# Gated delta-rule attention with two FFNs on Trainium2: the norm of k as a diagonal of k times k, and the squares of q added to those of the output on POOL

## The chip, the cores and the metric

One Trainium2 chip, 8 cores; each core computes one of 8 batch elements with a program of its own data and no communication. The time of a run is the device time of the slowest core in microseconds, and the figure used is the median of several runs. Engines: PE is TensorE, DVE is VectorE, ACT is ScalarE, POOL is GpSimd, SP is SyncE.

## The reference

Per batch element, x is 256 tokens x 256 features, all float32. The attention has 32 heads of 128:

```
h = rmsnorm(x) * norm1_w
q, k, v = silu(short_conv(h @ wq|wk|wv))        # 4 taps, per channel
g = -exp(A_log) * softplus(h @ f_a @ f_b + dt_bias);  beta = sigmoid(h @ b_w)
q = q * rsqrt(sum(q*q) + 1e-6) / sqrt(128);  k = k * rsqrt(sum(k*k) + 1e-6)
for each token: S = S*exp(g); S += beta * k (v - k S); o = q S
og = o * sigmoid(h @ g_a @ g_b);  og *= rsqrt(mean(og*og) + 1e-6)
x1 = x + (og * onorm_w) @ wo;   x1 = x1 + ffn(rmsnorm(x1));  x = layernorm(x + x1)
x = layernorm(x + ternary_ffn(x))
```

The kernel never normalizes q. The factor of q cancels in the last norm but for its epsilon, so instead of q's norm the sum of its squares, times 4 * 128 * 1e-6, is added to the mean of the squares of the unnormalized output.

## The kernel before, in words

The heads are worked on in 16 pairs (STEPS). Features lie on the 128 partitions and 2 heads x 256 tokens are the 512 columns, in CH = 4 chunks of 128 tokens. For each chunk the recurrence is turned into a triangular system, whose matrix and inverse grow over 7 levels (blocks of 1, 2, 4 ... 64 tokens). At each level PE multiplies k by k and by q (`pairs_level`), DVE and POOL multiply `kq` and `ksuf` by the decays of the other half block (`level_kq`, `level`), and the inverse is doubled (`inverse_p`, `inverse_xt`). Levels 0 to 4 work on diagonal blocks of 32 (`low`, `X_low`), 5 and 6 on larger ones (`high`, `X`).

Each engine has a list written out by hand, a function `slot(t)` that is run for t up to 18. It interleaves the pairs: f = t + 1 (projections, convolution taps), m = t (`sums`, norms, level 0), b = t - 1 (the levels), o = t - 2 (last inverse level, states, outputs) and l = t - 3 (norm of the output and the product with wo). Engines take their instructions strictly in this order and meet through semaphores. POOL's and ACT's slot t reach over into PE's slots t - 1, t and t + 1. Where t % 4 = 2 (3 of the slots) the decays of the next four pairs are computed as well: `decay_projection` on PE, `decay_exp`, `decay_ln`, `decays` on ACT, `decay_x`, `decay_exp1`, `decay_soft` on DVE. DMAs, all issued by SP, bring the weights of pairs ahead.

The lines that the change touches: ACT writes `ksuf` and `q_silu` (SiLU, L842), then squares both into `prods` (L849, L850). PE's `sums(m)` puts the 32x32 diagonal blocks of k^T q into bank MB[1] (L406) and, with `prods` as weights and a tile of ones, the sums of squares of k and q (L412). DVE's `norms(m)` takes them out: `sk` (L1125), `sq_eps` (L1126), the masked diagonal (L1127), then `rk` and `gamma`. POOL's `key_norms` (L1419) takes the square root of `sk` (`rho`), which DVE's `scaled_v` multiplies with the turned v into `r_tok` (L1142). v stands in the bank into which PE's `turn_k` (L547) writes next, so `turn_k` waits for `r_ready`, and PE's level 1 behind it waits for POOL's level 0 of `ksuf` (L1391). For the output, DVE's `gated_output` writes `z_T`, ACT squares it into `z_sq` (L957, signal `ssq_ready`), PE's `z_sums` (L603) sums it, DVE's `output_squares` (L1246) adds `sq_eps`, and POOL's `output_norms` (L1413) takes the power. POOL's list before:

```
def slot(t, front, middle, back, outp, last, ahead):
    b, o, l = t - 1, t - 2, t - 3
    ...
    if outp:
        level(6, o)
    if back:
        key_norms(b)
        level(0, b)
        level(1, b)
    if last:
        output_norms(l)
```

## Time and profile before

| | |
|---|---|
| median of 3 runs | 556.41 us (553.51 to 559.49) |
| the profiled execution | 553.41 us, of it the span of the slowest core, 6: 551.6 us |
| spans of the 8 cores | 540.9 to 551.6 us |
| mean granted TensorE clock of a core | 0.912 to 0.956 |
| busy on core 6: PE, DVE, ACT, POOL | 494.4, 385.8, 295.7, 233.7 us |

The span is first to last instruction of a core; 1.8 us lie outside it. Rows of the timeline merge instructions of one kind that follow each other. A matmul of float32 shows as two records. The brackets at the end of a row give the idle time of the engine before it and what released it. PEclk is the granted clock as a share of 2.4 GHz. All times of rows are from core 6.

### The profile page before, as it was taken

What the parts mean: (1) busy time and instruction counts of PE and PEld (TensorE: products, weight loads), DVE (VectorE), ACT (ScalarE), POOL (GpSimd) and SP (SyncE); (2) the same over time, 40 slices, a digit from 0 to 9 for tenths busy, and PEclk for the clock granted to TensorE, in tenths of its full rate; (3) what the DMA queues carried; (4) which work ended last, traced back from release to release, by engine and by line L of the source; (5) the groups of instructions that cost most, each with busy time, mean ns of one, the idle gap of its engine ahead of it and who ended that gap; (6) DMA issues with size and microseconds to landing.
All of it is one profiled execution on the core that took longest, in us unless ns stands there. A gap on an engine that the chain in (4) does not pass through costs nothing. (4 is left out here: it accounts for less than half of the span.)

```text
span 551.6 us, 26179 instructions; the slowest of 8 cores (540.9 to 551.6 us)
## 1 busy us (share of the span) xinstructions
PE 494.4 (90%) x11158; PEld 405.2 (73%) x11158; DVE 385.8 (70%) x1026; ACT 295.7 (54%) x751; POOL 233.7 (42%) x320
## 2 busy tenths in 40 slices
PE   6967999898989998999988989998998998889995
PEld 6755777677767866887877767877786877778883
DVE  1877669897868798778886988886789655133324
ACT  3733556974637569556564787564556442521010
POOL 3053354455464644555645445546365563110000
PEclk9978789999999999799999999999799988898887
DMA  7983011121212111212120211121100000000000
GB/s 213 301 260 102 6 48 41 31 71 32 72 29 87 48 39 31 71 32 71 32 88 25 61 31 60 33 61 32 60 14 22 24 2 4 2 1 1 0 1 19
DMA packets 23395, 29.79 MB, mean 54 GB/s; under 512 B 4656, under 2 KB 15856, under 8 KB 23280
## 3 DMA queue, kind: packets, MB, share of 16 engines
q1 hardware_dynamic: 23280, 28.11, 17.1%
q8 instruction: 89, 1.46, 1.1%
q14 instruction: 26, 0.21, 0.1%
HBM read 27.84 MB, written 0.26 MB: 51 GB/s over the span
## 5 line engine op out<-in xcount | busy, mean ns | idle before, releaser
L1391 POOL TENSOR_TENSOR ksuf<-ksuf,totals 128x256 f32<-128x256 f32 x96 | 68.5, 713 | 168.7 <-PE bank L442 93.4
L1108 DVE SCALAR_TENSOR_TENSOR conv<-bank,conv_all,conv 128x253 f32<-128x253 f32 (+2 forms) x288 | 124.7, 474 | 8.5 <-issue 0.4
L391 PE MATMUL bank<-hT,w_qkv 128*128 128x256 f32 x384 | 101.4, 411 | 0.0
L391 PEld LDWEIGHTS bank<-hT,w_qkv 128*128 128x128 f32 x384 | 73.7, 202 | 11.1
L1155 DVE TENSOR_TENSOR kq<-kq,totals 128x512 f32<-128x512 f32 x96 | 71.2, 742 | 15.2 <-PE bank L446 15.0
L826 ACT ACTIVATE conv<-bank,conv_all 128x256 f32<-128x256 f32 x96 | 40.0, 470 | 39.7 <-PE bank L391 39.2
L442 PE MATMUL bank<-kq,ksuf 128*32 128x32 f32 x2560 | 38.5, 200 | 8.4 <-ACT high L910 4.7
L871 ACT ACTIVATE X_low<-bank 128x64 f32<-128x64 f32 x64 | 14.3, 224 | 58.1 <-PE bank L515 56.3
L515 PE MATMUL bank<-X_low,IP_low 32*32 32x16 f32 x2048 | 30.6, 181 | 12.6 <-issue 7.6
L442 PEld LDWEIGHTS bank<-kq,ksuf 128*32 128x32 f32 x2560 | 29.4, 112 | 16.1 <-issue 13.2
L92 PE MATMUL bank<-ident 128*128 128x128 f32 x178 | 31.4, 325 | 8.1 <-DMA ident<-in_identity 3.8
L1391 POOL TENSOR_TENSOR ksuf<-ksuf,decay 128x256 f32<-128x256 f32 x16 | 19.6, 1228 | 44.2 <-DVE kq L1155 41.8
L515 PEld LDWEIGHTS bank<-X_low,IP_low 32*32 32x32 f32 x2048 | 24.3, 108 | 18.7 <-issue 13.0
L1174 DVE COPY_PREDICATED low<-masks_low,bank 128x128 f32<-128x128 int32 x80 | 27.6, 345 | 14.1 <-PE bank L442 13.9
L1394 POOL TENSOR_TENSOR totals<-totals 128x128 f32<-128x128 f32 (+4 forms) x80 | 36.3, 453 | 0.0
L473 PE MATMUL bank<-X_low,low 32*32 32x16 f32 x2048 | 29.8, 183 | 6.8 <-DVE X_low L1213 5.1
L615 PE MATMUL bank<-w_on,z_T 128*128 128x256 f32 x128 | 34.5, 392 | 1.5 <-issue 1.5
L473 PEld LDWEIGHTS bank<-X_low,low 32*32 32x32 f32 x2048 | 23.6, 110 | 16.0 <-issue 12.5
L92 PEld LDWEIGHTS bank<-ident 128*128 128x128 f32 x178 | 27.5, 229 | 10.4 <-DMA ident<-in_identity 3.8
L1223 DVE SCALAR_TENSOR_TENSOR y_sb<-bank,f_norm,y_sb 128x256 f32<-128x256 f32 x64 | 27.9, 478 | 7.6 <-PE bank L615 6.1
L1213 DVE STREAM_TRANSPOSE X_low<-X_low 128x128 f32<-128x128 f32 x64 | 19.7, 307 | 14.1 <-ACT X_low L871 13.6
L1400 POOL TENSOR_TENSOR kq<-ksuf,decay 128x512 f32<-128x512 f32 x16 | 20.4, 1272 | 19.6 <-ACT ksuf L842 19.6
(162 smaller groups left out, 1028.1 us busy)
## 6 DMA issues: line engine op xcount, KB each, us to landing
w_qkv<-in_w_qkv SPq DMA_DIRECT2D x48, 256.0 KB, 3.7
w_o<-in_wo SPq DMA_DIRECT2D x16, 256.0 KB, 2.7
w<-in_w SPq DMA_DIRECT2D x3, 1024.0 KB, 11.0
g_b<-in_g_b SPq DMA_DIRECT2D x16, 128.0 KB, 2.2
f_b<-in_f_b SPq DMA_DIRECT2D x13, 128.0 KB, 3.6
gate_T<-in_gate SPq DMA_DIRECT2D x1, 704.0 KB, 12.2
up_T<-in_up SPq DMA_DIRECT2D x1, 704.0 KB, 10.8
down_T<-in_down SPq DMA_DIRECT2D x1, 640.0 KB, 10.9
```

The source lines that it names most:

```text
L92: pe.matmul(into[:, 0:P], ident[:, :], ident[:, :], start=True, stop=True)
L391: mm = pe.matmul(projected(i, s)[:, e * S:(e + 1) * S], w_qkv[:, s % 2, i, k, e * HD:(e + 1) * HD], hT[:, k, :], start=(k == 0), stop=(k = ...
L442: mm = pe.matmul(ab_view(l)[c:c + BLK, :, n, :], block_cols(ksuf[:, s % 2, :], n, c // BLK), halves_of_two(kq[:, j, :, n * P + c:n * P + c ...
L473: mm = pe.matmul(PB[rows, n * HB:(n + 1) * HB], low[rows, l, n * BLK:(n + 1) * BLK], halves(X_low[rows, s % 2, 0, n * BLK:(n + 1) * BLK], ...
L515: mm = pe.matmul(XTB[rows, n * HB:(n + 1) * HB], IP_low[rows, l - 1, n * BLK:(n + 1) * BLK], halves(X_low[rows, s % 2, 1, n * BLK:(n + 1) ...
L615: mm = pe.matmul(MB[1][:, n * D:(n + 1) * D], z_T[:, chunk(2 * i + n)], w_on[:, i, :], start=True, stop=True)
L826: op = act.activation(conv[:, i, e * S:(e + 1) * S], projected(i, s)[:, e * S:(e + 1) * S], ACT.Copy, scale=conv_all[:, i, head, TAPS - 1: ...
L1108: op = dve.scalar_tensor_tensor(out=acc, in0=projected(i, s)[:, e * S:(e + 1) * S - back], scalar=conv_all[:, i, head, TAPS - 1 - back:TAP ...
L1155: dve.tensor_tensor(view, view, tot.unsqueeze(1).unsqueeze(3).to_broadcast([P, 2, r, m]), ALU.mult).then_inc(kq_up, 1)
L1223: op = dve.scalar_tensor_tensor(out=y, in0=MB[1][:, n * D:(n + 1) * D], scalar=f_norm[:, 2 * i + n:2 * i + n + 1], in1=y, op0=ALU.mult, op ...
L1391: pool.tensor_tensor(view, view, right.unsqueeze(2).to_broadcast([P, right.shape[1], m]), ALU.mult).then_inc(ks_up, 1)
L1394: pool.tensor_tensor(total(s, l + 1), tot[:, :, 0], tot[:, :, 1], ALU.mult).then_inc(total_up, 1)
```

## The change

ACT squares only q, into a new tile `q_sq` of four buffers, scaled so that it can be added to the squares of the output. PE's `sums` multiplies the diagonal blocks of `ksuf` with `ksuf` and `q_silu` side by side, 64 columns in one matmul in place of 32; the matmuls with `prods` as weights are gone. DVE masks the k-k block with the identity and reduces it along the free axis to get `sk`. `q_silu` has two buffers. A new POOL step, `add_q_squares(l)`, adds `q_sq` to `z_sq` and signals `zq_ready`, for which PE's `z_sums` now waits; it stands in POOL's slot between `level(6, o)` and `key_norms(b)`. DVE's `output_squares` adds a constant in place of `sq_eps`.

```diff
 GAP = 8
-QK = 2 * CH * GAP
+Q_PART = 2 * 128 * EPS ** 0.5
 FFN_LOADS = 12
...
     conv = sb("conv", [P, 3, COLS])
-    ksuf = sb("ksuf", [P, 2, COLS])
-    q_silu = sb("q_silu", [P, COLS])
+    ksuf_q = sb("ksuf_q", [P, 2, 2, COLS])
+    ksuf, q_silu = ksuf_q[:, 0, :, :], ksuf_q[:, 1, :, :]
     v_silu = sb("v_silu", [P, COLS])
     kq = sb("kq", [P, 4, 2, COLS])
-    prods = sb("prods", [P, 2, COLS])
     totals = sb("totals", [P, COLS])
...
     rho = sb("rho", [P, CH])
-    sq_eps = sb("sq_eps", [P, 4, CH])
+    kk_eps = sb("kk_eps", [P, CH, BLK])
     X = sb("X", [P, 2, 2, CH * P])
...
     z_sq = sb("z_sq", [P, COLS])
+    q_sq = sb("q_sq", [P, 4, COLS])
     w_on = sb("w_on", [P, 2, D])
...
     ks0_mm, r1_ready, u1_mm, u1_ready = sem("ks0_mm"), sem("r1_ready"), sem("u1_mm"), sem("u1_ready")
-    o_mm, z_ready, ssq_ready = sem("o_mm"), sem("z_ready"), sem("ssq_ready")
+    o_mm, z_ready, ssq_ready, zq_ready = sem("o_mm"), sem("z_ready"), sem("ssq_ready"), sem("zq_ready")
...
         return AB[:, 0:2 * n * i].rearrange("p (k n i) -> p k n i", k=2, n=n)
+    def diagonals():
+        return MB[1][:, 0:2 * CH * BLK].rearrange("p (k n i) -> p k n i", k=2, n=CH)
...
                     pe.wait_ge(const_set, 3)
-                pe.wait_ge(squares_ready, s + 1)
+                pe.wait_ge(silu_ready[0], s + 1)
+                pe.wait_ge(silu_ready[1], s + 1)
                 need(pe, y_added, 2 * (s - 2))
                     for b, rows in enumerate(blocks):
-                        c = QK + n * BLK
-                        pe.matmul(MB[1][rows, c:c + BLK], block_cols(ksuf[:, s % 2, :], n, b),
-                                  block_cols(q_silu, n, b), start=True, stop=True)
-                for n in range(CH):
-                    for a in range(2):
-                        for r in (0, HALF):
-                            c = GAP * (CH * a + n)
-                            mm = pe.matmul(MB[1][r:r + HALF, c:c + GAP], prods[:, a, n * P + r:n * P + r + HALF], ones[:, :],
-                                           start=True, stop=True)
+                        mm = pe.matmul(diagonals()[rows, :, n, :], block_cols(ksuf[:, s % 2, :], n, b),
+                                       ksuf_q[:, :, s % 2, n * P + b * BLK:n * P + (b + 1) * BLK], start=True, stop=True)
                 mm.then_inc(sums_mm, 1)
...
-                pe.wait_ge(ssq_ready, s + 1)
+                pe.wait_ge(zq_ready, s + 1)
                 pe.wait_ge(k_ready, capped(s + 2))
...
                 if i == 1:
-                    need(act, squares_ready, s)
-                    need(act, sums_mm, s)
-                    need(act, kq_init, s)
+                    need(act, squares_ready, s - 1)
+                    need(act, sums_mm, s - 1)
+                    need(act, kq_init, s - 1)
                 if i == 2:
                     need(act, v_turned, s)
-                dst = (ksuf[:, s % 2, :], q_silu[:, :], v_silu[:, :])[i]
+                dst = (ksuf[:, s % 2, :], q_silu[:, s % 2, :], v_silu[:, :])[i]
                 act.activation(dst, conv[:, i, :], ACT.Silu).then_inc(silu_ready[i], 1)
...
-                act.wait_ge(silu_ready[0], s + 1)
                 act.wait_ge(silu_ready[1], s + 1)
-                need(act, sums_mm, s)
-                act.activation(prods[:, 0, :], ksuf[:, s % 2, :], ACT.Square)
-                act.activation(prods[:, 1, :], q_silu[:, :], ACT.Square).then_inc(squares_ready, 1)
+                need(act, zq_ready, s - 3)
+                act.activation(q_sq[:, s % 4, :], q_silu[:, s % 2, :], ACT.Square, scale=Q_PART).then_inc(squares_ready, 1)
...
                 need(dve, bt_full, s - 1)
-                kk, qq = (MB[1][:, GAP * CH * a:GAP * CH * (a + 1)].rearrange("p (n g) -> p n g", g=GAP)[:, :, 0]
-                          for a in range(2))
-                qk = MB[1][:, QK:QK + CH * BLK].rearrange("p (n i) -> p n i", n=CH)
-                dve.tensor_scalar(sk[:, :], kk, EPS, None, ALU.add)
-                dve.tensor_scalar(sq_eps[:, s % 4, :], qq, EPS, 4 * HD * EPS, ALU.add, ALU.mult)
-                dve.tensor_tensor(low[:, LOW + s % 2, :].rearrange("p (n i) -> p n i", n=CH), qk,
-                                  eye_blocks[:, :].unsqueeze(1).to_broadcast([P, CH, BLK]), ALU.mult).then_inc(bt_init, 1)
+                eye = eye_blocks[:, :].unsqueeze(1).to_broadcast([P, CH, BLK])
+                dve.scalar_tensor_tensor(out=kk_eps[:, :, :], in0=diagonals()[:, 0, :, :], scalar=EPS, in1=eye, op0=ALU.add,
+                                         op1=ALU.mult)
+                dve.tensor_tensor(low[:, LOW + s % 2, :].rearrange("p (n i) -> p n i", n=CH), diagonals()[:, 1, :, :], eye,
+                                  ALU.mult).then_inc(bt_init, 1)
+                dve.drain()
+                dve.tensor_reduce(sk[:, :], kk_eps[:, :, :], mybir.AxisListType.X, ALU.add)
                 dve.drain()
...
                 need(dve, f_ready, s)
-                dve.scalar_tensor_tensor(out=f_arg[:, :],
-                                         in0=MB[1][:, 0:CH * GAP].rearrange("p (n g) -> p n g", g=GAP)[:, :, 0],
-                                         scalar=1.0 / HD, in1=sq_eps[:, s % 4, :], op0=ALU.mult, op1=ALU.add
-                                         ).then_inc(f_arg_ready, 1)
+                dve.tensor_scalar(f_arg[:, :], MB[1][:, 0:CH * GAP].rearrange("p (n g) -> p n g", g=GAP)[:, :, 0],
+                                  1.0 / HD, 4 * HD * EPS * EPS, ALU.mult, ALU.add).then_inc(f_arg_ready, 1)
...
                 pool.wait_ge(k_init, s + 1)
-                pool.tensor_tensor(kq[:, s % 4, 1, :], q_silu[:, :], decay_of(s), ALU.mult).then_inc(kq_init, 1)
+                pool.tensor_tensor(kq[:, s % 4, 1, :], q_silu[:, s % 2, :], decay_of(s), ALU.mult).then_inc(kq_init, 1)
+            def add_q_squares(s):
+                pool.wait_ge(ssq_ready, s + 1)
+                pool.wait_ge(squares_ready, s + 1)
+                pool.tensor_tensor(z_sq[:, :], z_sq[:, :], q_sq[:, s % 4, :], ALU.add).then_inc(zq_ready, 1)
...
                     level(6, o)
+                if last:
+                    add_q_squares(l)
                 if back:
                     level(0, b)

```

## Rows read from the trace of the kernel before

**Rows 1.** Page, busy time of each engine over the span: us (share) xinstructions.
```profile
PE 494.4 (90%) x11158; PEld 405.2 (73%) x11158; DVE 385.8 (70%) x1026; ACT 295.7 (54%) x751; POOL 233.7 (42%) x320
```

**Rows 2.** Timeline of PE, 250.7 to 266 us: start, duration, instructions merged, idle before.
```profile
250.73 0.46 PE L406 MATMUL bank<-q_silu,ksuf 128*32 128x32 f32 x32
251.12 1.11 PE L412 MATMUL bank<-ones,prods 128*64 128x8 f32 x32
252.16 0.38 PE L473 MATMUL bank<-X_low,low 32*32 32x16 f32 x24
...
254.86 0.64 PE L446 MATMUL bank<-kq,ksuf 128*32 128x64 f32 x16
255.43 0.44 PE L515 MATMUL bank<-X_low,IP_low 32*32 32x16 f32 x32
...
261.13 0.44 PE L484 MATMUL bank<-X,high 128*32 128x64 f32 x16
261.51 1.13 PE L538 MATMUL bank<-gaT,g_b 128*128 128x256 f32 x4
...
264.77 0.38 PE L547 MATMUL bank<-ident,ksuf 128*128 128x128 f32 x2
265.08 0.46 PE L442 MATMUL bank<-kq,ksuf 128*32 128x32 f32 x32
```

**Rows 3.** List of waits, whole span: us in total, times, longest.
```profile
DVE kq L1155 <- PE bank L446: 15.0, 13, 3.4
...
PE bank L442 <- ACT high L910: 4.7, 14, 0.3
```

**Rows 4.** Timeline of DVE in the same slot.
```profile
254.25 0.15 DVE L1125 TENSOR_SCALAR sk<-bank 128x4 f32<-128x4 f32 x1
...
254.38 0.28 DVE L1127 TENSOR_TENSOR low<-bank,eye_blocks 128x128 f32<-128x128 f32 x1
...
262.67 0.73 DVE L1155 TENSOR_TENSOR kq<-kq,decay 128x512 f32<-128x512 f32 x1
263.33 0.67 DVE L1142 TENSOR_TENSOR r_tok<-bank,rho 128x512 f32<-128x512 f32 x1
263.92 0.33 DVE L1199 SCALAR_TENSOR_TENSOR first_y<-low,gamma 128x128 f32<-128x128 f32 x1
...
265.44 0.31 DVE L1208 STREAM_TRANSPOSE X_low<-X_low 128x128 f32<-128x128 f32 x1
```

**Rows 5.** Timeline of ACT in the same slot, the output's square.
```profile
262.26 0.64 ACT L957 ACTIVATE z_sq<-z_T 128x512 f32<-128x512 f32 x1
```

**Rows 6.** Timeline of POOL in the same slot.
```profile
258.88 1.01 POOL L1419 TENSOR_TENSOR rho<-sk,powers 128x4 f32<-128x4 f32 x1
262.69 1.41 POOL L1391 TENSOR_TENSOR ksuf<-ksuf,decay 128x256 f32<-128x256 f32 x1 [2.81 <-DVE kq L1155]
...
275.33 1.27 POOL L1400 TENSOR_TENSOR kq<-ksuf,decay 128x512 f32<-128x512 f32 x1
```

**Rows 7.** Timelines of POOL, DVE, ACT and PE in a slot with a decay group.
```profile
203.57 0.84 POOL L1391 TENSOR_TENSOR ksuf<-ksuf,decay 128x256 f32<-128x256 f32 x1 [3.60 <-DVE kq L1155]
...
207.15 0.68 DVE L1142 TENSOR_TENSOR r_tok<-bank,rho 128x512 f32<-128x512 f32 x1
...
209.46 0.65 DVE L1092 TENSOR_SCALAR expx<-expx 128x1024 f32<-128x1024 f32 x1
...
208.75 0.62 ACT L957 ACTIVATE z_sq<-z_T 128x512 f32<-128x512 f32 x1
...
210.89 1.05 ACT L802 ACTIVATE expx<-expx 128x1024 f32<-128x1024 f32 x1
...
209.15 0.38 PE L547 MATMUL bank<-ident,ksuf 128*128 128x128 f32 x2
...
219.68 0.44 PE L473 MATMUL bank<-X_low,low 32*32 32x16 f32 x32 [1.54 <-DVE X_low L1213]
```

**Rows 8.** Timeline, all engines, end of the last slot.
```profile
485.30 0.63 ACT L957 ACTIVATE z_sq<-z_T 128x512 f32<-128x512 f32 x1 [1.72 <-DVE z_T L1239]
...
485.98 0.64 PE L603 MATMUL bank<-ones,z_sq 128*64 128x8 f32 x16
```

**Rows 9.** Windows: us, busy (xinstructions) of PE, PEld, DVE, ACT, POOL, granted clock, DMA share, GB/s.
```profile
223.10:250.70 27.60, 26.42 (x671) 21.70 (x670) 20.61 (x57) 15.14 (x41) 14.13 (x20) 0.90 0.17 51
250.70:275.50 24.80, 24.04 (x671) 19.65 (x670) 21.02 (x57) 15.22 (x42) 13.10 (x20) 1.00 0.18 57
```

## The prediction

> **What bounds the kernel now.** I read the busy shares first, then the list of waits, then the timeline of each engine over one head pair ("slot"), because an average says nothing about which wait ends last. PE is busy 90% of the span, DVE 70%, ACT 54%, POOL 42% [rows 1]. In the slot from 250.70 to 275.50 us PE works 24.04 of 24.80 us [rows 9]: the steady state is PE's own in-order list, and a microsecond taken from PE counts only if what PE meets next is ready, while a microsecond that PE waits is lost in full, there being nothing to catch it up with. Where PE waits now, it is for ACT: in 14 of the slots the level-0 pair products (L442) start 0.34 us late because `copy_high(6)` of the pair before is not done, and in 12 or 13 slots DVE's level-5 factor (L1155) waits on the level-5 products, 15.0 us in all [rows 3]. So the part of the slot behind `sums` is a near tie of three engines.
>
> **PE's sums.** Removed: 16 matmuls that took 32 records and 1.04 us from the first to what follows (251.12 to 252.16); the q-k diagonal before them spaces 32 records over 0.39 us [rows 2]. New: 16 matmuls, same weights, 64 columns in place of 32. No row has this shape on four quadrants. Below: the old 32-column spacing, 0.39 us. Above: the level-5 products, 8 matmuls of 64 columns in 0.57 us (254.86 to the next entry), so 1.14 us for 16; the level-6 inverse (L484), also 8 matmuls of 64 columns, takes 0.38 us to the next entry, so 0.76 us for 16 [rows 2]. I take 0.55, nearer to the low end, since that row has the same two halves of weights in flight. Saving: 1.43 - 0.55 = 0.9 us a slot, ends 0.3 and 1.04. The wait of `sums` moves from the squares to the SiLUs, which are earlier; nothing waits there in the steady state.
>
> **DVE's norms.** Before: `sk`, `sq_eps`, the masked q-k block (0.28 us), reciprocal, gamma; `sk` starts at 254.25 and the masked block at 254.38 [rows 4]. New: a masked addition over 128x128 (nearest the same 128x128 operation, 0.28 to 0.33), the masked block, a drain, a reduction of 128x128 to 128x4, then the same two. The reduction has no row; it reads what the masked block reads, so about 0.28, ends 0.15 (the small operation) and 0.33. That makes DVE's piece 0.45 us longer (0.2 to 0.6). What covers it is DVE's wait for the level-5 products, 1.15 us in the mean over 13 slots [rows 3]. The saving of PE reaches the end of the slot only through this wait: a slot gains the smaller of 0.9 and (its wait less about 0.2), nothing in the slots where DVE does not wait. Over the 13 slots that is 5 us, ends 0 and 12.
>
> **ACT.** One square of two goes, 0.6 us a slot. It lies ahead of a copy that waits for PE anyway: nothing. The double-buffered q removes waits that are not late now: nothing. `output_squares` becomes one operation of the same size: nothing. The first two sums stand in the start-up, where PE waits for the squares: about 1 us gained. No DMA is added or moved.
>
> **POOL: the added instruction and where it stands.** `add_q_squares(l)` is a 128x512 addition of two SBUF operands; the same shape and kind (L1400) takes 1.27 us [rows 6]. In slot t it is put behind `level(6, t-2)` and ahead of `key_norms(t-1)` and `level(0, t-1)`, and it waits for `ssq_ready` of pair t-3, the square of the output. POOL is strictly in order, so what is queued behind that wait is: `rho`, then the level-0 factor of k, then the rest. In the trace `rho` runs at 258.88 [rows 6], but the square it would now stand behind runs at 262.26, ending 262.90 [rows 5]. It cannot come sooner: ACT does it behind the copies of the last inverse level, which follow PE's L484 at 261.13 [rows 2]. The order is the same in all 14 pairs that have both.
>
> From 262.90, in us after it, with 0.05 to 0.1 for each signal: addition to 1.35; `rho` 1.0, to 2.35; DVE's `scaled_v` (r_tok, 0.68 [rows 4]) to 3.1. PE's `turn_k` waits for r_tok (both use one bank), and PE's level-1 products behind it wait for POOL's level-0 factor, 0.84 to 1.41 us behind `rho` [rows 6, 7]. So `turn_k` starts at 266.0 where it started at 264.77, and the level-1 products at 266.35 to 266.7 where they started at 265.08 [rows 2]: 1.2 to 1.9 us, I take 1.6.
>
> Nothing absorbs it. DVE stands at `scaled_v` from 263.4 until 265.3, so the first inverse level (five operations, last at 265.44 [rows 4]) and what follows slide by 1.9 us, but PE took its product 0.9 us after that, so PE's list behind slides by the same 1.6. For 9 ordinary slots 14.4 us.
>
> In the three slots with a decay group the square stands behind ACT's exponentials: 208.75 to 209.37, when r_tok had run at 207.15 and `turn_k` at 209.15 [rows 7]. New: addition to 210.7, `rho` to 211.75, r_tok 211.8 to 212.5, `turn_k` 212.6, 3.4 us late. And more: DVE's second `exp1` (209.46) follows `first_level`, so it slides to 214.1, and ACT's logarithm (210.89), the eight decays and the table load behind it slide as far; at their end PE already waits 1.54 us [rows 7]. With 210.11 as the old end of `exp1` and 0.1 for each signal I get 4.35 us for the slot, ends 3.4 and 4.7; three slots 13 us.
>
> The last pairs: 2.0 us for pair 12's slot (no projection ahead of `turn_k`), 2.6 for pair 13's, and in the last slot the addition is bare between the square and PE's sum of it (485.30 and 485.98 [rows 8]): 1.3. Together 5.9.
>
> **The shared port.** DVE's level-0 factor, two SBUF operands, runs from 262.67 for 0.73 us [rows 4], and POOL's factor beside it takes 1.41 us where without such a neighbour it takes 0.84 [rows 6, 7]. The addition would start at 262.95, inside it. The Trainium skill, "SBUF — State Buffer", section "Who interferes with whom", says that a VectorE instruction with two SBUF inputs and a GpSimd one that reads SBUF exclude each other for a whole instruction. By that rule, which those two rows bear out, the addition starts 0.4 us late and POOL's later factor may run free; it speaks against this change only within the ends above.
>
> **The sum.** 14.4 + 13 + 5.9 = 33.3 lost, 5 + 1 = 6 gained: +27. To this comes TensorE's clock. In the slot from 223.10 the granted clock is 0.90 in the mean, part of it at 1.2 instead of 2.4 GHz, and PE's same work takes 26.42 us instead of 24.04 [rows 9]; it came after PE had stood 1.54 us at the end of the decay slot [rows 7]. Of some five idles near 1.5 us in the steady state two were followed by such a stretch. Now 12 slots have one of that size or more: 12 x 2/5 x 2.4 = 11.5 us as the upper end, 0 the lower. PE also waits about 15 us in all for nothing that the profile shows, and part of that may fall into the new waits. Net I take +4. Against its own execution: 553.4 + 31 = 584 us; that execution is 3 us under the median of the runs, 556.4, so the time to be measured is 556.4 + 31 = 587 us.
>
> **The rivals.**
> Faster: the wait on POOL is hidden (the square is done earlier in most slots than in this trace, or r_tok has slack I don't see), and only the shorter sums are left: 556.4 - 6 = 550, or at best 556.4 - 13 x 0.9 = 545. For it: PE is the busiest engine, and POOL idles 58%. Against it: `turn_k` follows the square by 2.5 us in ordinary slots and 0.4 in decay slots, and the new chain needs 3.1. It would need the square 0.6 us earlier in ordinary slots and 2.7 in decay slots. Chance 0.04.
> No change: the wait costs 0.6 us or less a slot, cancelling the gain: 556. Against it the same numbers. 0.03.
> Less slow: it costs as worked out in ordinary slots, but the decay slots lose only once, because PE and ACT already wait there (1.54 us): 3 x 2 instead of 3 x 4.35, and the fetch idles shrink: 587 - 7 - 8 = 572. 0.25.
> Much slower: each new wait of PE is followed by a stretch at 1.2 GHz, 14 x 2.4 us instead of 4: 587 + 30 = 617; half of that 602. For it: the two cases seen. Against it: the three idles without. 0.15.
> That the change doesn't do what it says: the squares of q are scaled so that they add up to the old term, and both diagonals come out of one product; I see no wait left out. Within 0.01.
> Forecast as worked out: 0.52.
>
> **How the numbers follow.** Likeliest 587. Low end 568: the less slow case with the sum's saving at its upper end. High end 606: half of the clock case with 1.9 us an ordinary slot. A measurement of this kernel tells about 1% from nothing. Faster by over 1%: 0.04; within: 0.03; slower: 0.93.
>
> **What would show it.** In the profile after: the matmuls of L412 gone, `sums` near 0.55 us. POOL's new addition starts about 0.1 us behind ACT's square in every slot, with POOL idle before it for ACT; `rho`, 1.3 us later; DVE idle 1.5 to 2 us before r_tok in ordinary slots, 4 in decay slots, and PE idle before `turn_k` (L547 of before), 1.2 to 1.6 and 3.4 us. Slots of some 27.5 us instead of 26, decay slots 36 instead of 31.5. The wait of L442 for ACT's copy stays. I'd be wrong if POOL's addition finds its square done, if PE does not wait at `turn_k`, or if PE's slots grow by less than 0.6 us.

## The result, and the profile after

The changed kernel takes 596.75 us in the median of four runs (596.07 to 597.24), the kernel before, timed beside it, 556.72 us (four runs). The ratio is 1.072, with a 95% interval of 1.066 to 1.078: slower by 40 us, where 587 us (568 to 606) and 31 us were forecast. In some executions the cores of one die run at a lower clock and take longer; all ratios here leave these out, the medians do not, so the quotient of two medians can differ a little from the ratio. In the profiled execution core 2 is the slowest, with a span of 594.8 us; all eight cores lie between 585.9 and 594.8 us, their mean granted clocks between 0.889 and 0.912 (before 0.912 to 0.956). All rows of after are from core 2.

The busy line of the page answers to [rows 1]. PE works 504.9 us in a span that is 43 us longer, so its share falls from 90 to 85%. That is 10.5 us more than before with 512 records fewer, at a mean granted clock of 0.897 on this core against 0.942. POOL has 16 instructions more, the additions.

```profile
PE 504.9 (85%) x10646; PEld 406.5 (68%) x10646; DVE 391.3 (66%) x1026; ACT 287.3 (48%) x735; POOL 255.2 (43%) x336
```

PE's timeline over one ordinary slot, the answer to [rows 2]: start, duration, instructions merged, idle before.

```profile
297.70 0.65 PE L410 MATMUL bank<-ksuf_q 128*32 128x64 f32 x32
...
298.28 0.44 PE L471 MATMUL bank<-X_low,low 32*32 32x16 f32 x32
...
299.24 1.99 PE L395 MATMUL bank<-hT,w_qkv 128*128 128x256 f32 x8 [0.51 <-ACT gate_th L922]
...
306.33 0.43 PE L493 MATMUL bank<-minus_P,X_low 32*32 32x32 f32 x8 [0.69 <-DVE minus_P L1183]
...
307.63 0.45 PE L482 MATMUL bank<-X,high 128*32 128x64 f32 x16
...
313.18 0.41 PE L545 MATMUL bank<-ident,ksuf_q 128*128 128x128 f32 x2 [1.74 <-POOL ksuf_q L1385]
...
313.52 0.46 PE L440 MATMUL bank<-kq,ksuf_q 128*32 128x32 f32 x32
```

Read it in two halves. The sums (L410) now take 0.58 us to the next entry instead of 1.43. Then PE stands three times where it did not stand before: 0.51 us at the projection for ACT's `gate_th`, 0.69 us for DVE's `minus_P`, and 1.74 us at `turn_k` (L545). Measured from the last inverse level (L482, before L484), `turn_k` starts after 5.55 us instead of 3.64, and the level-1 products (the last row) after 5.89 instead of 3.95.

The other engines in the same stretch, the answer to [rows 4 to 6]:

```profile
308.74 0.63 ACT L953 ACTIVATE z_sq<-z_T 128x512 f32<-128x512 f32 x1
...
309.42 0.74 DVE L1151 TENSOR_TENSOR kq<-kq,decay 128x512 f32<-128x512 f32 x1
309.44 1.83 POOL L1407 TENSOR_TENSOR z_sq<-z_sq,q_sq 128x512 f32<-128x512 f32 x1 [4.23 <-ACT z_sq L953]
311.24 1.01 POOL L1419 TENSOR_TENSOR rho<-sk,powers 128x4 f32<-128x4 f32 x1
312.23 0.83 POOL L1385 TENSOR_TENSOR ksuf_q<-ksuf_q,decay 128x256 f32<-128x256 f32 x1
312.34 0.69 DVE L1138 TENSOR_TENSOR r_tok<-bank,rho 128x512 f32<-128x512 f32 x1 [2.18 <-issue]
```

This is the whole new chain: square to 309.37, addition to 311.27, `rho` to 312.25, `r_tok` to 313.03, `turn_k` at 313.18. POOL had stood 4.23 us for the square, with `rho` queued behind. The bracket at L545 names POOL's `ksuf_q` factor, which ends at 313.06, as its releaser; but the wait written at `turn_k` is for `r_tok`, which ends at 313.03. Two events 0.03 us apart can't be told apart by a releaser's name, and here both descend from the addition.

The same chain in the second decay slot answers to [rows 7]:

```profile
339.10 0.44 PE L482 MATMUL bank<-X,high 128*32 128x64 f32 x16
...
342.33 0.61 ACT L953 ACTIVATE z_sq<-z_T 128x512 f32<-128x512 f32 x1
343.02 1.26 POOL L1407 TENSOR_TENSOR z_sq<-z_sq,q_sq 128x512 f32<-128x512 f32 x1 [10.80 <-ACT z_sq L953]
344.24 1.02 POOL L1419 TENSOR_TENSOR rho<-sk,powers 128x4 f32<-128x4 f32 x1
345.35 0.69 DVE L1138 TENSOR_TENSOR r_tok<-bank,rho 128x512 f32<-128x512 f32 x1 [4.53 <-issue]
...
346.19 0.41 PE L545 MATMUL bank<-ident,ksuf_q 128*128 128x128 f32 x2 [3.29 <-POOL ksuf_q L1385]
```

And the waits of the whole span (us in total, times, longest), the answer to [rows 3]:

```profile
POOL z_sq L1407 <- ACT z_sq L953: 92.5, 16, 10.9
...
PE bank L545 <- POOL ksuf_q L1385: 28.6, 14, 3.6
...
PE bank L493 <- DVE minus_P L1183: 10.1, 15, 1.4
...
PE bank L395 <- ACT gate_th L922: 3.5, 8, 0.5
```

Before, PE's wait at `turn_k` was 1.3 us in all, in one slot, the wait for `minus_P` 0.4 us, also in one, and there was none for `gate_th`.

Four slots by windows, as in [rows 9] (length, busy of PE, PEld, DVE, ACT, POOL, granted clock, DMA share, GB/s). The third is a decay slot:

```profile
269.20:297.80 28.60, 24.68 (x646) 19.54 (x647) 22.27 (x57) 14.72 (x41) 13.60 (x19) 0.94 0.17 49
297.80:324.50 26.70, 23.32 (x646) 18.65 (x650) 21.19 (x57) 14.66 (x41) 15.74 (x21) 1.00 0.21 58
324.50:360.80 36.30, 30.54 (x664) 23.86 (x667) 27.99 (x70) 24.76 (x57) 16.58 (x22) 0.91 0.11 35
360.80:390.00 29.20, 26.21 (x648) 20.93 (x646) 20.75 (x58) 14.70 (x41) 15.50 (x21) 0.88 0.15 43
```

The best of the ordinary slots shown, all at full clock, is 26.7 us against 24.8 before [rows 9]: 1.9 us, as much as `turn_k` is later. Around that delay two differences cancel: the part from `sums` to the last inverse level is 0.47 us shorter (9.93 against 10.40), the part behind `turn_k` 0.47 us longer (11.22 against 10.75). The others are 28.6 and 29.2 us, mostly because part of them ran at 1.2 GHz. These are not the extremes: over the nine ordinary slots (those without a decay group, less the first two and the last two) and all eight cores a slot is 26.5 to 31.2 us, in the mean 28.7, where it was 24.3 to 29.7 and 26.2 before. How much of the 40 us is chain, how much clock, and whether the shorter sums bring anything, had to be taken apart.

### The profile page after: what moved, and what is told of

Its sections match the earlier page's. It is cut to its first block and busy times, and to the rows that moved or that the text cites. A ratio compares the mean times of both kernels' runs of the same rounds, so it can differ in the third digit from the quotient of the medians.

```text
span 594.8 us, 25183 instructions; the slowest of 8 cores (585.9 to 594.8 us)
## 1 busy us (share of the span) xinstructions
PE 504.9 (85%) x10646; PEld 406.5 (68%) x10646; DVE 391.3 (66%) x1026; ACT 287.3 (48%) x735; POOL 255.2 (43%) x336
## 3 DMA queue, kind: packets, MB, share of 16 engines
q8 instruction: 85, 1.39, 1.0%
## 5 line engine op out<-in xcount | busy, mean ns | idle before, releaser
L1385 POOL TENSOR_TENSOR ksuf_q<-ksuf_q,totals 128x256 f32<-128x256 f32 x96 | 64.2, 669 | 149.3 <-PE bank L440 96.9
L395 PE MATMUL bank<-hT,w_qkv 128*128 128x256 f32 x384 | 99.5, 405 | 4.1 <-ACT gate_th L922 3.5
L1407 POOL TENSOR_TENSOR z_sq<-z_sq,q_sq 128x512 f32<-128x512 f32 x16 | 25.3, 1583 | 92.5 <-ACT z_sq L953 92.5
L867 ACT ACTIVATE X_low<-bank 128x64 f32<-128x64 f32 x64 | 14.4, 225 | 75.2 <-PE bank L513 73.2
L440 PE MATMUL bank<-kq,ksuf_q 128*32 128x32 f32 x2560 | 41.6, 209 | 5.7 <-issue 2.3
L613 PE MATMUL bank<-w_on,z_T 128*128 128x256 f32 x128 | 44.3, 478 | 0.0
L440 PEld LDWEIGHTS bank<-kq,ksuf_q 128*32 128x32 f32 x2560 | 32.3, 121 | 15.0 <-issue 10.4
L513 PE MATMUL bank<-X_low,IP_low 32*32 32x16 f32 x2048 | 32.1, 185 | 10.1 <-issue 6.7
L1388 POOL TENSOR_TENSOR totals<-totals 128x128 f32<-128x128 f32 (+4 forms) x80 | 38.2, 478 | 0.0
L471 PE MATMUL bank<-X_low,low 32*32 32x16 f32 x2048 | 31.5, 187 | 7.6 <-DVE X_low L1209 2.8
L1138 DVE TENSOR_TENSOR r_tok<-bank,rho 128x512 f32<-128x512 f32 x16 | 11.0, 690 | 39.3 <-issue 39.3
L513 PEld LDWEIGHTS bank<-X_low,IP_low 32*32 32x32 f32 x2048 | 25.5, 113 | 15.4 <-issue 9.5
L545 PE MATMUL bank<-ident,ksuf_q 128*128 128x128 f32 x32 | 7.1, 306 | 28.6 <-POOL ksuf_q L1385 28.6
## 6 DMA issues: line engine op xcount, KB each, us to landing
w<-in_w SPq DMA_DIRECT2D x3, 1024.0 KB, 10.5
```

Source lines behind the costliest of these rows:

```text
L395: mm = pe.matmul(projected(i, s)[:, e * S:(e + 1) * S], w_qkv[:, s % 2, i, k, e * HD:(e + 1) * HD], hT[:, k, :], start=(k == 0), stop=(k = ...
L440: mm = pe.matmul(ab_view(l)[c:c + BLK, :, n, :], block_cols(ksuf[:, s % 2, :], n, c // BLK), halves_of_two(kq[:, j, :, n * P + c:n * P + c ...
L471: mm = pe.matmul(PB[rows, n * HB:(n + 1) * HB], low[rows, l, n * BLK:(n + 1) * BLK], halves(X_low[rows, s % 2, 0, n * BLK:(n + 1) * BLK], ...
L513: mm = pe.matmul(XTB[rows, n * HB:(n + 1) * HB], IP_low[rows, l - 1, n * BLK:(n + 1) * BLK], halves(X_low[rows, s % 2, 1, n * BLK:(n + 1) ...
L613: mm = pe.matmul(MB[1][:, n * D:(n + 1) * D], z_T[:, chunk(2 * i + n)], w_on[:, i, :], start=True, stop=True)
L1385: pool.tensor_tensor(view, view, right.unsqueeze(2).to_broadcast([P, right.shape[1], m]), ALU.mult).then_inc(ks_up, 1)
```

## The experiments

A ratio is always to the kernel before, run on the same chip beside it, with its 95% interval.

### The sums alone, and the wait alone

`no_add` is the changed kernel without POOL's addition; PE's sum of the output waits for ACT's square itself, and q's part of the norm is left out.

```diff
-                pe.wait_ge(zq_ready, s + 1)
+                pe.wait_ge(ssq_ready, s + 1)
...
-                if last:
-                    add_q_squares(l)
```

> The changed kernel without POOL's addition: the squares of q are made but not added, so q's part of the norm (the epsilon term) is left out, and z_sums waits for the square of the output alone. Theory and rival A: 549 us (545 to 554), the gain of the sums by itself. Rival B (sums and reduction are the loss): 590 to 597. If it is faster than the moved version by more than 2 us, the addition costs something even off the path.

Measured: 551.57 us, 0.993 (0.990 to 0.997). Met. It holds all of the change except the addition, and is 0.7%, some 4 us, faster. The loss is the addition's, with its wait; the shorter sums give back little.

`wait_only` is the reverse: the kernel before, with nothing but the wait of POOL for the square in the place of the addition.

```diff
+                if last:
+                    pool.wait_ge(ssq_ready, l + 1)
                 if back:
                     key_norms(b)
```

> The kernel before with nothing but the wait of POOL for the output's square, at the place where the changed kernel has its addition; no addition, old sums. Theory: in ordinary slots rho starts 1.8 us behind the last inverse level's start, r_tok ends at 3.6 and turn_k starts at 3.7 (3.64 before), level 1 at 4.25 (3.95): 0.3 us a slot; in the 3 decay slots turn_k starts 5.8 behind it in place of 3.64, about 3 us a slot; with the last pairs and some clock 568 us (562 to 575). Rival A (only the addition's work matters): 556 to 558. So wait and addition together make the loss in ordinary slots, the wait alone most of it in decay slots.

Measured: 577.39 us, 1.038 (1.033 to 1.043). A wait with no work behind it costs 21 us; 562 to 575 us were expected, so the loss is larger than that range. POOL's rows in the ordinary slot and in a decay slot (core 1) show how:

```profile
309.55 1.45 POOL L1419 TENSOR_TENSOR rho<-sk,powers 128x4 f32<-128x4 f32 x1 [3.92 <-ACT z_sq L957]
...
343.41 1.01 POOL L1419 TENSOR_TENSOR rho<-sk,powers 128x4 f32<-128x4 f32 x1 [10.44 <-ACT z_sq L957]
```

`rho` now runs beside DVE's level-0 factor, where it takes 1.45 us instead of 1.01, and in decay slots it is held for 10.44 us. In ordinary slots `turn_k` starts 4.18 us behind the last inverse level (3.64 before), in decay slots 5.87. So of this kernel's 21 us some 8 (mean of eight cores; 11 on this one) lie in the three decay slots (35.0 to 35.7 us long here, 31.2 to 32.4 on core 6 before). In the ordinary slots the wait alone delays `turn_k` by 0.54 of the 1.9 us; the rest there is the addition's own 1.83 us, less the 0.44 us by which `rho` is no longer held up.

### Another place for the addition

`moved` puts the addition behind `level(0, b)`, so that neither `rho` nor the level-0 factor stands behind it.

```diff
-                if last:
-                    add_q_squares(l)
                 if back:
                     key_norms(b)
                     level(0, b)
+                if last:
+                    add_q_squares(l)
+                if back:
```

> The changed kernel with POOL's addition of the squares of q moved behind level(0, b), ahead of level(1, b); all else as in the changed kernel. Theory (the wait for the output's square, ahead of rho and of level 0 of k, is the loss): both are now ahead of it, turn_k follows the last inverse level by 3.6 us again (5.54 in the changed kernel), and what is left is the shorter sums: 550 us (545 to 554), 0.99 of the kernel before. Rival A (POOL's own 1.3 to 1.8 us of work and its port are the loss, wherever it stands): 585 to 597. Rival B (the 64-column sums and the reduction on DVE are the loss): 590 to 597.

Measured: 569.34 us, 1.023 (1.018 to 1.029). Two thirds of the loss is gone, but the expected 550 was missed. `turn_k` is back at 3.64 us, as expected; something else costs 18 us against `no_add`. The timeline of DVE, POOL and PE at that place, core 0:

```profile
245.95 1.27 POOL L1407 TENSOR_TENSOR z_sq<-z_sq,q_sq 128x512 f32<-128x512 f32 x1
245.98 1.39 DVE L1200 TENSOR_TENSOR first_y<-first_y,gamma 128x128 f32<-128x128 f32 x1
...
248.89 0.44 PE L471 MATMUL bank<-X_low,low 32*32 32x16 f32 x32 [0.97 <-DVE low L1170]
```

A small DVE product of two SBUF operands starts 0.03 us behind the addition and ends with it. Over all 16 it takes 1036 ns in the mean; the group of this line in the changed kernel, then in `moved`:

```profile
L1200 DVE TENSOR_TENSOR first_y<-first_y,gamma 128x128 f32<-128x128 f32 x16 | 4.7, 293 | 1.2
```

```profile
L1200 DVE TENSOR_TENSOR first_y<-first_y,gamma 128x128 f32<-128x128 f32 x16 | 16.6, 1036 | 1.2
```

DVE ends its first inverse level a microsecond late, and PE waits for it in 10 slots, 10.9 us in all.

`moved_memset` tests whether it is what POOL reads that holds DVE, or the time that POOL takes: it is `moved` with the addition replaced by a memset of about the same length (q's part is missing from its norm).

```diff
-                pool.tensor_tensor(z_sq[:, :], z_sq[:, :], q_sq[:, s % 4, :], ALU.add).then_inc(zq_ready, 1)
+                pool.memset(scratch[:, :], 0.0).then_inc(zq_ready, 1)
```

> The moved version (569.3 us) with POOL's addition turned into a memset of a scratch tile of 1370 columns, 1.27 us of POOL's time as well, but with nothing read from SBUF; q's part of the norm is left out. In the moved version DVE's product of two SBUF operands beside the addition took 1.39 us in place of 0.29. Port theory: it takes 0.3 to 0.4 us here, and the time falls to 552 to 556 us. Rival (POOL's list, not the port: level 1 of k and total come 1.3 us later): 565 to 570.

Measured: 560.82 us, 1.005 (1.000 to 1.009), between the two expectations. The groups show the memset with about the addition's length, and the DVE product that took 1036 ns in the mean in `moved` back at 293 (the product behind it, L1203, too: 293 instead of 506):

```profile
L1408 POOL MEMSET scratch<- 128x1370 f32 x16 | 19.8, 1239 | 23.6 <-ACT z_sq L954 23.5
...
L1201 DVE TENSOR_TENSOR first_y<-first_y,gamma 128x128 f32<-128x128 f32 x16 | 4.7, 293 | 1.2
```

So the reading, not the time, holds DVE up. It is worth the difference of the two ratios, 0.019 (uncertain by about 0.007), or about 10 us of `moved`'s 18 over `no_add`. The other 0.011 remains when nothing is read. The profiled executions say where, in the mean of their eight cores: the nine ordinary slots add up to 243.9 us in `moved`, but to 235.9 with the memset and 235.2 in `no_add`, so there the reading is nearly all. The three decay slots add up to 101.0, 100.2 and 96.1 us: these 4 us are lost to the place, with or without a read.

`decay_moved` moves the addition in the three decay slots alone.

```diff
-                if last:
+                late = t % GROUP == 3 and t < STEPS - 1
+                if last and not late:
                     add_q_squares(l)
...
                     level(0, b)
+                if last and late:
+                    add_q_squares(l)
```

> The changed kernel with the addition behind level(0, b) only in the 3 slots with a decay group, in its old place in the others. Theory: these three win back 4.4 us each, and a little clock: 582 us (577 to 586). Rival A and B: no change, 597. If the decay slots lose only once, because PE and ACT wait there anyway: 590.

Measured: 587.00 us, 1.060 (1.052 to 1.068). The direction is right; its gain over the changed kernel is 6.5 us by the difference of the two ratios (0.012, uncertain by about 0.010) and 9.8 by the medians, where 13 to 15 were expected. In the mean of eight cores the three decay slots add up to 99.4 us, against 109.3 in the changed kernel and 97.0 before. On core 0 two of them are 32.3 us, and one stayed at 36.1 although its `turn_k` is at 3.64 again: there PE stands in the middle of a run of matmuls for nothing that the profile names, and from 230.00 to the end of that slot the granted clock is 0.77.

```profile
234.51 0.40 PE L513 MATMUL bank<-X_low,IP_low 32*32 32x16 f32 x14 [2.27 <-issue]
```

`early` lets the addition find its square done: ACT squares the output right behind the SiLU, ahead of the output copies, and POOL adds before `level(5, o)`.

```diff
# ACT
+                if outp:
+                    square_z(o)
...
-                if outp:
-                    square_z(o)
# POOL
+                if last:
+                    add_q_squares(l)
...
-                if last:
-                    add_q_squares(l)
```

> The changed kernel with ACT's square of the output right behind the SiLU of v (where ACT then waits for PE's projection), and POOL's addition ahead of level(5, o), where POOL waits for PE; nothing of it is ahead of rho or level 0 of k any longer, and DVE has only the convolution taps beside it, which read one operand from PSUM. Theory (wait ahead of rho, and in the moved version the lock between POOL's addition and DVE's additions and products of two SBUF operands): about what the version without the addition gives, 551 us (548 to 555), 0.99 of the kernel before. Rival A (POOL's 1.3 us of work cost what they cost wherever they stand): 565 to 570, as the moved version.

Measured: 557.25 us, 1.003 (0.999 to 1.007), between the two. `turn_k` is at 3.64 again, and every addition takes its bare time:

```profile
L1407 POOL TENSOR_TENSOR z_sq<-z_sq,q_sq 128x512 f32<-128x512 f32 x16 | 20.5, 1280 | 42.8 <-ACT z_sq L953 42.8
```

With the order of two lists altered, the same arithmetic costs as much as the kernel before instead of 7% more. It is still 1% behind `no_add`. Most of that stands in the waits of the two profiled executions: with the addition now ahead of POOL's level-5 factor, PE waits 3.5 us for that factor at L449, in two slots near the end, and 1.4 us for the bare addition in the last slot. `no_add` has neither wait, and the mean span of its eight cores is 5.7 us shorter.

### The clock

`filled` is the changed kernel with 8 (in decay slots 14) products of the identity ahead of `turn_k`, into a bank that is free there. No wait is taken away; PE works through the time in which it would stand.

```diff
+                if back and last:
+                    keep_warm(pe, 14 if t % GROUP == 3 and t < STEPS - 1 else 8, XB, ident)
```

> The changed kernel (596.75 us) with 8 matmuls of the identity (14 behind a decay slot) in PE's list ahead of turn_k, into a bank that nobody reads then: they fill the 1.9 and 3.4 us in which PE waits for r_tok, and remove no wait. Clock theory: the stretches at 1.2 GHz that follow these waits go, mean granted clock from 0.90 to 0.94, time 580 to 586 us. If the clock costs little: 595 to 599, and more if the filling is longer than the wait.

Measured: 587.45 us, 1.055 (1.047 to 1.064), near the clock theory, just above its 580 to 586: 9.4 us less than the changed kernel by the ratios (uncertain by about 6), with work added. The die medians of the clock rise from 0.894 and 0.901 to 0.949 on both dies:

```profile
die 0 (median of its cores): 580.1 us, clock 0.949
```

The windows of an ordinary slot and a decay slot (core 6) read

```profile
297.10:324.30 27.20, 25.42 (x661) 20.66 (x663) 20.99 (x57) 14.75 (x41) 15.90 (x22) 1.00 0.22 57
324.30:364.00 39.70, 33.75 (x686) 27.12 (x690) 27.27 (x69) 24.70 (x57) 16.81 (x21) 0.92 0.13 32
```

The wait itself stays: `turn_k` is 5.54 us behind the last inverse level in ordinary slots and 7.10 in decay slots, as in the changed kernel. What changes is the stretch behind it. Over nine ordinary slots and eight cores, the granted clock between `turn_k` and the next sums is below 1.00 in 39 of 72 in the changed kernel, in 5 of 72 here, and was in 8 of 72 before; an ordinary slot is 27.8 us in the mean instead of 28.7. Decay slots became longer (37.5 against 36.4 in the mean, 39.7 in the one shown). That isn't the filling, since `turn_k` starts no later; in the one shown PE stands 2.55 us behind it in the middle of L513 for nothing that the profile names. So the clock cost about 9 us, and more than that if the decay slots' loss is chance.

### PE adds, and which list sets the sums' half of the slot

`pe_adds` takes the sum of both squares on PE: each product of `z_sq` with the ones is followed by one of `q_sq` that accumulates into it, 8 more matmuls in a slot, and POOL's addition is gone.

```diff
+                        pe.matmul(MB[1][r:r + HALF, n * GAP:(n + 1) * GAP], z_sq[:, n * P + r:n * P + r + HALF],
+                                  ones[:, :], start=True, stop=False)
+                        mm = pe.matmul(MB[1][r:r + HALF, n * GAP:(n + 1) * GAP], q_sq[:, s % 4, n * P + r:n * P + r + HALF],
+                                       ones[:, :], start=False, stop=True)
```

> The changed kernel without POOL's addition: PE adds instead, by a second set of 8 matmuls with q's squares as weights, accumulated onto the 8 of the output's squares. 16 more records of 36 ns, 0.57 us a slot, in PE's list, 16 slots: 551.6 + 9 = 560 us (557 to 563), if PE's time counts in full. If PE's list has slack there: 552 to 554.

Measured: 555.43 us, 0.994 (0.989 to 0.999), with all of the arithmetic. By the slowest core it can't be told from `no_add` (0.993). By the mean span of all eight cores it can: 549.5 us in the mean of the runs behind the ratio against 545.5, on chips where the kernel before has 548.0 and 548.5. So PE's 0.57 us a slot is paid for. A slot without a slow stretch or an unexplained stop shows where; first one of the kernel before, then one of `pe_adds` (core 0):

```profile
166.47 0.46 PE L406 MATMUL bank<-q_silu,ksuf 128*32 128x32 f32 x32
...
176.32 0.45 PE L484 MATMUL bank<-X,high 128*32 128x64 f32 x16
...
190.72 0.46 PE L406 MATMUL bank<-q_silu,ksuf 128*32 128x32 f32 x32
```

```profile
397.94 0.65 PE L410 MATMUL bank<-ksuf_q 128*32 128x64 f32 x32
...
407.88 0.45 PE L482 MATMUL bank<-X,high 128*32 128x64 f32 x16
...
422.75 0.65 PE L410 MATMUL bank<-ksuf_q 128*32 128x64 f32 x32
```

From the sums to the last inverse level it is 9.85 us before and 9.94 in `pe_adds`; from there to the next sums 14.40 and 14.87. The best slot of `no_add` has 9.94 and 14.39. So the second half, in which the added matmuls stand, is PE's: they cost 0.48 us of it. In such a slot the first half does not become shorter at all, though PE was spared 0.85 us in it: there PE is not what sets the end. The list of waits points to DVE's `minus_P`; the row of `no_add` and that of `pe_adds`:

```profile
PE bank L493 <- DVE minus_P L1182: 10.0, 15, 1.4
```

```profile
PE bank L493 <- DVE minus_P L1186: 9.8, 14, 1.4
```

Is it DVE's order (the norms, 0.4 us longer, stand ahead of the level-5 factor) or its whole list? Three kernels put the level-5 factor `level_kq(5)` and `turn_x(4)` ahead of the norms: `pe_adds_kq5`, `early_kq5`, and as a control `before_kq5`, the same move in the kernel before.

```diff
-                if middle:
-                    norms(m)
                 if back:
                     ...
+                if middle:
+                    norms(m)
```

> The version in which PE adds (0.994 of the kernel before), with DVE's level-5 factor and the transpose behind it moved ahead of the norms. In it the level-5 products come 3.35 us behind the gated output, but the factor only at 4.70, since DVE's norms end then. Theory (the gain of the shorter sums is held back by the norms ahead of that factor): factor at 4.05, the copy of the level-6 block and the last inverse level 0.4 to 0.6 us earlier, 13 slots: 547 to 551 us against 556.4, 0.985. Rival (PE waits for minus_P and ACT anyway, which hang on the taps behind it): 0.99 to 0.995, no change.

> The early version (1.003 of the kernel before) with the same move on DVE. Theory: 0.99 to 0.995. It also tells, beside the other, what the addition on POOL costs where it is off the path: PE's 16 records cost 0.57 us a slot, so if POOL's is free this one is the faster; in the runs so far it was slower by 0.9%.

> Control: the kernel before with the same move on DVE alone. There DVE mostly waits for the level-5 products behind the norms (15.0 us in 13 slots), so with the norms behind the factor that time is not used and the norms (0.9 us) come later: 555 to 562 us, 1.00 to 1.01. If it gains as much as the other two, the move and not the shorter sums makes their gain.

Measured: 580.18 us, 1.050 (1.044 to 1.056); 577.66 us, 1.046 (1.040 to 1.052); 593.33 us, 1.075 (1.068 to 1.082). All three missed by far, and the control shows that the move itself is bad. PE's wait for `minus_P` in `pe_adds_kq5`, then in `before_kq5`:

```profile
PE bank L493 <- DVE minus_P L1186: 24.5, 15, 1.8
```

```profile
PE bank L495 <- DVE minus_P L1187: 21.5, 15, 1.7
```

DVE's and POOL's rows show two causes. First DVE in the kernel before, then DVE and POOL in `before_kq5` (core 3):

```profile
255.01 0.16 DVE L1132 TENSOR_TENSOR gamma<-rk,beta_all 128x4 f32<-128x4 f32 x1
255.55 0.69 DVE L1155 TENSOR_TENSOR kq<-kq,totals 128x512 f32<-128x512 f32 x1 [0.38 <-PE bank L446]
```

```profile
286.29 0.69 DVE L1155 TENSOR_TENSOR kq<-kq,totals 128x512 f32<-128x512 f32 x1 [0.94 <-PE bank L446]
...
287.58 1.27 POOL L1406 TENSOR_TENSOR kq<-q_silu,decay 128x512 f32<-128x512 f32 x1
...
287.92 0.96 DVE L1132 TENSOR_TENSOR gamma<-rk,beta_all 128x4 f32<-128x4 f32 x1
```

The norms, whose input is ready long before, had filled DVE's wait for the level-5 products. Moved away, they leave it bare: 0.94 us instead of 0.38. And they now run beside POOL's product of q, which holds up `gamma`, a tiny product of two SBUF operands: 0.96 us instead of 0.16 (866 ns in the mean of 16, before 169; in `pe_adds_kq5` 488, in `early_kq5` 469). Together 1.36 us, which is what `minus_P` is later in this slot, 9.71 us behind the sums instead of 8.35. So in the control more than half of the delay is the same kind of hold-up as in `moved`, brought about by the new neighbour, and less than half is the wait laid bare. The idles of PE that follow lower the clock as well (0.860 to 0.912 in `before_kq5`).

If DVE's list is what ends that half, the k-k diagonal, which makes DVE's norms longer, should be left alone. `k_sums` is the kernel before with q's half of the change only: k's sum of squares stays on the ones-matmuls (L412), q's is added by PE as in `pe_adds`.

```diff
-                    for a in range(2):
+                    for a in range(1):
...
-                dve.tensor_scalar(sq_eps[:, s % 4, :], qq, EPS, 4 * HD * EPS, ALU.add, ALU.mult)
...
+                        mm = pe.matmul(MB[1][r:r + HALF, n * GAP:(n + 1) * GAP], q_sq[:, s % 4, n * P + r:n * P + r + HALF],
+                                       ones[:, :], start=False, stop=True)
```

> The kernel before with only q's part changed, and without POOL: k's sum of squares stays in the old form (a square on ACT, 8 matmuls with a column of ones, a small operation on DVE), q's squares are added by PE as in pe_adds. Against pe_adds (0.994) PE has about 0.3 us more in each sums, DVE 0.45 us less in each norms. Theory (in the part of the slot behind the sums DVE's list is the bound of the kernels with short sums, since PE there waits for minus_P): 0.985 to 0.99 of the kernel before, 546 to 551 us, PE's wait at L495 small again. Rival (PE's list is the bound): 0.999, 556 us.

Measured: 549.98 us, 0.988 (0.984 to 0.993). The time is as the theory had it and not as the rival had it, and it is the lowest of all, though its interval overlaps those of `no_add` and `pe_adds`. PE's wait for `minus_P` is

```profile
PE bank L496 <- DVE minus_P L1190: 4.2, 8, 0.6
```

But the gain is not where the theory puts it. In the best slots the first half is 9.82 us instead of the 9.94 of `pe_adds`, 0.12 less and not 0.45, and the whole slot 24.70 us instead of 24.81, which is still more than the 24.25 of the kernel before. The mean granted clock of these runs is higher (0.957, the kernel before beside it 0.948). Why this kernel as a whole is 1.2% faster is open.

## Why the prediction was right, and where it was off

**The mechanism.** Right: the wait stands in POOL's in-order list ahead of `rho` and level 0. The square came late for all 16 additions, and in the 14 slots that have both so did `r_tok`, `turn_k` and level 1. Taking only the addition out turns 1.072 into 0.993; putting only the wait in gives 1.038.

**The sums and the norms.** PE's sums: forecast 0.55 us, measured 0.58. DVE's norms: forecast 0.45 us longer; the masked k-k row starts at 301.22 and the reciprocal at 302.14, 0.92 us where it was 0.51, so 0.41. The reduction takes 0.29 us (forecast 0.28). What this brings at the end: forecast 6 us, measured 4 (`no_add`). The prediction had the level-5 wait as the gate and ACT's copy as the next one; the wait of L440 for ACT's copy was to stay. This failed: the copy's wait has gone, and DVE's `minus_P` came in its place, 10.1 us in 15 slots, with ACT's `gate_th` ahead of it, 3.5 us in 8. Where nothing else stops PE, a slot of `no_add` is no shorter than one before (24.33 and 24.25 us): DVE's list between the gated output and `minus_P` eats all that PE saves. The gain comes from slots in which PE used to be held up in that half; in the mean of nine ordinary slots and eight cores the half is 10.15 us in the changed kernel, 10.77 before. In the list of before it is almost only PE's weight load that waits for `minus_P`, and briefly, because there PE arrived later:

```profile
PEld bank L495 <- DVE minus_P L1187: 4.5, 14, 0.5
```

**The chain in ordinary slots.** Forecast 1.6 us, ends 1.2 and 1.9; measured 1.9, so 17 us over 9 slots and not 14.4. The term that was mis-sized is the addition: it took 1.83 us, not 1.27, because it starts 0.02 us behind DVE's level-0 factor. The Trainium skill, "SBUF — State Buffer", section "Who interferes with whom", has the two exclude each other for a whole instruction when VectorE reads two SBUF inputs and GpSimd reads SBUF. The traces agree on both sides of it: 1.83 us against 1.26 without such a neighbour, and in `moved`, the other way round, DVE's product 1.39 us beside an addition but 0.29 beside a memset, which reads nothing. The forecast had seen the collision but put it within its ends. `turn_k` itself waits 0.15 us behind `r_tok`.

**The chain in decay slots.** Forecast 3.4 us at `turn_k` and slots of 36 us; measured 3.4 to 3.5 (7.09 us behind the inverse level, 3.64 before) and 36.0 to 36.3 us on core 2. Forecast 4.35 us a slot, measured 4.1 in the mean of the eight cores. Right in place and size; the rival in which these slots lose only once is out. DVE's idle ahead of `r_tok` was forecast at 1.5 to 2 and 4 us, and is 2.18 and 4.53.

**The clock.** Forecast +4 us net, up to 11.5; `filled` shows about 9. The mean clock of the cores fell by some 0.04, and stretches at 1.2 GHz followed PE's idles of 1.7 to 3.6 us, of which there is now one in every slot. The forecast counted two cases in five and then took the net down by guess; 39 of the 72 ordinary ones had such a stretch behind `turn_k`, 8 of 72 before. It is the term that was off most, and the main reason why ordinary slots are 28.7 us in the mean and not 27.5. The rival with a stretch in every slot (602 to 617 us) did not come: 33 of the 72 had none, the slot from 297.80 among them.

**The account.** Ordinary slots 17, decay slots 13, the last pairs 5.9 (as forecast), clock 9, less 4 for the sums: 41 us, where 40 were measured and 31 forecast. By this estimate 5 of the 9 to 10 us that were missed are the clock, 3 the lock, 2 the sums. The rows give the same loss by place. The mean span of the eight cores grew by 42.8 us between the two profiled executions: 22.3 in the nine ordinary slots (16.7 because `turn_k` is later, 11.1 behind it, 5.6 gained ahead of it), 12.3 in the three decay slots, 9.3 in the last two, and 1.1 gained at the start. So the last pairs were sized too small as well: `turn_k` is 2.4 and 2.8 us later there (forecast 2.0 and 2.6) and the bare addition 1.4, the rest is clock or not known.

**The range.** The measured 596.75 us lies inside it. The low end does not follow from the words that give it: 572 less 7 for the sums' upper end is 565, not 568.

**Open.** What delays the decay slots of `moved_memset` by 4 us in all; what PE's stops without a named releaser are, 2.27 us in `decay_moved` and 2.55 in `filled`; why `k_sums` is faster than the kernel before although its best slots are not.

## What to carry to other kernels

Before a small operation is put on an idle engine, look at what stands behind it in that engine's list and when its own input arrives: here POOL idled 58% of the span, and a 1.27 us addition cost 44 us, because it waited for a late square ahead of work on the path. A sum that PE already makes can take another operand by accumulation: here that cost 0.5 us a slot, though PE is the busiest engine, and the addition on the idle one cost 44 us in all. Before work is taken from the busiest engine, look at what it meets next: here it stood for another engine as long as it had been spared. And an instruction that fills a wait is not in the way: try the order with a control in the old kernel, and look in the trace of the control for what the new neighbours do to each other.

## What the runs showed of the hardware

A DVE operation as small as 128x128 is held for nearly the whole of a POOL addition of 128x512 (1.39 us instead of 0.29), and POOL is held likewise by DVE: the addition 1.83 us instead of 1.26, the power of 128x4 1.45 instead of 1.01. Even a DVE product of 128x4 took 0.96 us instead of 0.16 when it started 0.34 us behind a POOL product. In all these rows the one that starts second pays. The 16 matmuls of 64 columns on 32-row blocks (32 records in 0.58 us) cost half as much again as those of 32 columns (0.39 us for 32 [rows 2]), not twice as much: wide right-hand sides are cheap here. And filling PE's waits of 1.7 to 3.3 us with useless products made the changed kernel 1.7% faster (uncertain by about 1%).
